# A decoder layer on eight cores: attention engines in another order, three blocks joined into one, norms by tile

**Profile.** How to read it: one execution, slowest core, us unless ns; L and a number is a source line. 1 busy time by engine, 2 the same in 40 slices (tenths; PEclk the granted TensorE clock), 3 DMA queues, 4 the chain that set the end, 5 groups by cost and what they waited for, 6 DMA issues and landing times. The chain is left out here.

```text
span 445.2 us, 6773 instructions; the slowest of 8 cores (442.7 to 445.2 us)
## 1 busy us (share of the span) xinstructions
PE 415.5 (93%) x2443; PEld 352.7 (79%) x2443; DVE 256.6 (58%) x654; ACT 261.6 (59%) x589; POOL 230.0 (52%) x187
## 2 busy tenths in 40 slices
PE   8989889999999999999999978679999999999994
PEld 4668678888888888888887646349999999999993
DVE  4685466565766657655665678776734434433335
ACT  5477975876858677687675238645535535535110
POOL 0184645354464544644310023429999989889200
PEclk9999999999999999999999998999999999999998
DMA  8898210121201111010000069400546836740001
GB/s 210 218 322 267 77 50 15 60 66 61 61 6 64 61 58 50 1 60 0 1 2 0 1 166 316 181 2 1 185 106 182 250 130 189 192 174 14 1 0 49
DMA packets 21250, 42.87 MB, mean 96 GB/s; under 512 B 1888, under 2 KB 4320, under 8 KB 21216
## 3 DMA queue, kind: packets, MB, share of 16 engines
q1 hardware_dynamic: 21216, 42.43, 31.2%
HBM read 41.90 MB, written 0.52 MB: 95 GB/s over the span
## 5 line engine op out<-in xcount | busy, mean ns | idle before, releaser
L247 POOL TENSOR_TENSOR vo_w_low<-vo_w,vo_hi 128x640 fp32r<-128x640 f32 x16 | 25.2, 1573 | 75.4 <-ACT vo_hi L241 75.4
L1545 ACT ACTIVATE silu<-bank 128x256 f32<-128x256 f32 x32 | 12.2, 380 | 66.3 <-PE bank L107 66.3
L760 ACT ACTIVATE probs<-probs,neg_max 128x256 f32<-128x256 f32 (+1 forms) x64 | 35.6, 557 | 22.6 <-DVE neg_max L856 22.3
L1635 DVE TENSOR_TENSOR bank<-bank,silu 128x256 f32<-128x256 f32 x32 | 13.8, 433 | 55.6 <-ACT silu L1545 55.3
L1673 POOL TENSOR_TENSOR expert_down_low<-expert_down,expert_down_hi 128x512 fp32r<-128x512 f32 x32 | 41.3, 1300 | 0.2 <-ACT expert_down_hi L1524 0.2
L1673 POOL TENSOR_TENSOR expert_gate_low<-expert_gate,expert_gate_hi 128x512 fp32r<-128x512 f32 x28 | 36.3, 1298 | 9.5 <-ACT expert_gate_hi L1524 5.3
L871 DVE TENSOR_TENSOR pt_lo<-bank,pt_hi 128x512 fp32r<-128x512 f32 (+1 forms) x64 | 28.3, 485 | 21.2 <-ACT pt_hi L775 20.9
L1673 POOL TENSOR_TENSOR expert_up_low<-expert_up,expert_up_hi 128x512 fp32r<-128x512 f32 x28 | 36.4, 1298 | 0.0
L105 PE MATMUL bank<-xt_hi,expert_up_hi 128*128 128x256 f32 x128 | 36.2, 283 | 0.0
L106 PE MATMUL bank<-xt_lo,expert_up_hi 128*128 128x256 f32 x128 | 36.2, 283 | 0.0
L107 PE MATMUL bank<-xt_hi,expert_up_low 128*128 128x256 f32 x128 | 36.2, 283 | 0.0
(11 more groups left out here) (323 smaller groups left out, 1349.3 us busy)
## 6 DMA issues: line engine op xcount, KB each, us to landing
expert_gate<-in_w_g SPq DMA_DIRECT2D x8, 1024.0 KB, 8.1
expert_up<-in_w_u SPq DMA_DIRECT2D x8, 1024.0 KB, 10.6
expert_down<-in_w_d SPq DMA_DIRECT2D x8, 1024.0 KB, 5.8
vo_w<-in_vo_w SPq DMA_DIRECT2D x8, 640.0 KB, 4.1
qk_w<-in_qk_w SPq DMA_DIRECT2D x8, 512.0 KB, 4.0
rope_w<-in_rope_w SPq DMA_DIRECT2D x8, 192.0 KB, 5.2
x_t<-in_x_t SPq DMA_DIRECT2D x4, 256.0 KB, 6.1
wa<-in_w_a SPq DMA_DIRECT2D x4, 256.0 KB, 6.5
```

What stands on the lines that cost most here:

```text
L247: nc.gpsimd.tensor_tensor(g.vo_lo[j // 2 % 2][:, j % 2], g.vo_w[j // 2 % 2][:, j % 2], g.vo_hi[:, j % 2].bitcast(F32), ALU.subtract).then_ ...
L760: last = nc.scalar.activation(row, row, ACT.Exp, scale=-1.0, bias=neg_max[:, j % 2, q:q + 1], accum_out=row_sum[:, j % 2, q:q + 1])
L1545: nc.scalar.activation(silu[:, f % 2, :], gate_up[f][:, 0:T], ACT.Silu).then_inc(silu_ready, 1)
L1635: nc.vector.tensor_tensor(h, gate_up[f][:, T:], silu[:, f % 2, :], ALU.mult).then_inc(h_ready, 1)
```

**Starting point.**

| what | value |
|---|---|
| time, median of 3 runs | 447.32 us (446.47 to 460.83) |
| the profiled execution: time, span | 447.11 us, 445.2 us |
| TensorE busy | 415.5 us, 93% |
| ScalarE, VectorE, GpSimd busy | 261.6, 256.6, 230.0 us |
| DMA | 42.87 MB, mean 96 GB/s |

**Reference program.**

```python
def attention(h):                                  # 16 heads, NOPE 128, ROPE 64, VD 128
    q = rmsnorm(h @ q_a_w.T, q_a_ln_w) @ q_b_w.T
    ckv_full = h @ kv_a_w.T
    kv = rmsnorm(ckv_full[..., :128], kv_a_ln_w) @ kv_b_w.T
    # rotary parts of q and of the shared key, causal softmax
    probs = softmax(where(causal, einsum('bhqd,bhkd->bhqk', query, key) * SCALE, -inf))
    return einsum('bhqk,bhkd->bhqd', probs, v).reshape(B, S, H * VD) @ o_w.T
def smooth_quant_linear(x, w):
    s = sqrt(max(amax_x, EPS) / max(amax_w, EPS))  # by column
    x_q, w_q = round_and_clip(x / s / x_scale), round_and_clip(w * s / w_scale)
    return x_q @ w_q.T * x_scale * w_scale.T
def quant_expert(x):
    gate, up = split(smooth_quant_linear(x, gate_up), 2)
    return smooth_quant_linear(silu(gate) * up, down)
def experts(x):
    weights = golden_weights(x, Wr, temperature)   # a zone of the sigmoid, else the top two
    h = silu(einsum('btd,edf->betf', x, Wg)) * einsum('btd,edf->betf', x, Wu)
    return einsum('bte,betd->btd', weights, einsum('betf,efd->betd', h, Wd))
x = layernorm(x + attention(x))
x = layernorm(x + quant_expert(x))
x = layernorm(x + experts(x))
```

**Modification.** Order of the attention steps, one block, norms and lowering.

In attention, the output fold of head 0 is made in the opening, key 2 goes ahead of the turn and mix of head 0 in slot 1, and in slot 16 an output product goes behind the first turn. VectorE lowers the last turn of a head before the key in even slots. ScalarE rounds the weights of heads 2 and 3 directly behind the keys of slots 0 and 1, and rounds the other weights of odd slots behind the output fold; GpSimd makes the rotary part of head pair 1 earlier and in another order.

The three phases become lists of functions that run behind one another in a single block. Tiles of the later phases lie over tiles of attention; expert 1's gate and up weights are fetched there as soon as the last reader of those tiles is done, and ScalarE rounds them in other places. In the first norm ScalarE applies three rows and VectorE one. The last gated tile of the quantised pair is multiplied by VectorE. In the second and third norm the two tiles are signalled singly, one normalised by VectorE and the other by ScalarE; GpSimd's lowering for the experts waits for the second norm. The inverse of the weight maxima moves from the first norm into attention.

The core of the diff, with changes of indentation left out:

```diff
     if odd:
-        steps += [ ("out", p - 1, 0), ("turn", j - 1, (2,)), ("mix", j - 1), ("out", p - 1, 1),
-                  ("key", j + 1), ("out", p - 1, 2), ("fold_o", j)]
+        steps += [("out", p - 1, 0), ("turn", j - 1, (2,)), ("mix", j - 1), ("out", p - 1, 1), ("key", j + 1),
+                  ("out", p - 1, 2), ("fold_o", j)]
         if not p:
-            steps.insert(2, steps.pop(5))
+            steps.insert(2, steps.pop(6))
     else:
-        steps.insert(0, ("out", p - 2, 3))
+        steps.insert(1 if j >= H else 0, ("out", p - 2, 3))
...
-OPENING = [("rope", 0), ("query", 0), ("key", 0)]
+OPENING = [("rope", 0), ("query", 0), ("key", 0), ("fold_o", 0)]
...
+def load_expert(sp, g, io, e, i, name):
+    sp.dma_start(g.raw[e][i][:], io[name][e].rearrange("(k p) n -> p k n", p=P)).then_inc(g.expert_in[e][i], 16)
...
+        sp.wait_ge(g.front_mm, USE_AT["query", H - 1] + 1)
+        sp.wait_ge(rope_turned, NP)
+        load_expert(sp, g, io, 1, 0, "w_g")
...
+        def normalised_behind(j):
+            if j == 0:
+                return "key", []
+            if j == 1:
+                return "mix", []
+            return ("key", []) if j % 2 and j + 1 < H else ("turn", [(2,)])
+        def weights_behind(j):
+            if j == 0:
+                return "key", []
+            return ("fold_o", []) if j % 2 and j + 1 < H else ("mix", [])
...
+                if kind == "key" and j < 2:
+                    round_query_key(nc, act, g, j + 2)
+                if j < H and (kind, rest) == normalised_behind(j):
                     normalise(j)
+                if (kind, rest) == weights_behind(j):
...
+                    if 0 < j < H - 3:
+                        round_query_key(nc, act, g, j + 3)
...
-                        round_query_key(nc, act, g, 2)
-                    if kind == "key" and j + 3 < H:
-                        round_query_key(nc, act, g, j + 3)
...
+            steps = slot_steps(j)
+            if j and j % 2 == 0 and j + 1 < H:
+                last_turn = steps.index(("turn", j - 1, (2,)))
+                steps.insert(last_turn - 1, steps.pop(last_turn))
+            for kind, n, *rest in steps:
...
+        lower_query_key(nc, pool, g, 2)
+        rope(1)
         pool.wait_ge(val_hi_ready, 1)
         nc.gpsimd.tensor_tensor(g.val_lo[:], g.val[:], g.val_hi[:].bitcast(F32), ALU.subtract).then_inc(val_ready, 1)
-            lower_query_key(nc, pool, g, 2)
-            for j in range(H):
+        lower_value_out(nc, pool, g, 1)
+        lower_rope(1)
+        lower_query_key(nc, pool, g, 3)
+        for j in range(1, H):
...
-        SCALAR_ROWS = (1, 3)
+    SCALAR_ROWS = (1, 2, 3)
...
+        sp.wait_ge(g.front_mm, USE_AT["mix", H - 1] + 1)
+        load_expert(sp, g, io, 1, 1, "w_u")
+        sp.wait_ge(g.front_mm, len(USES))
+        for e, i, name in ((0, 2, "w_d"), (1, 2, "w_d"), (2, 0, "w_g"), (2, 1, "w_u"), (2, 2, "w_d")):
+            load_expert(sp, g, io, e, i, name)
...
+        EARLY_ROWS = (3, 1)
         for i, w, n, tiles in LINEARS:
+            round_expert_rows(i, range(EARLY_ROWS[i]))
             act.wait_ge(ratio_ready, i + 1)
             nc.scalar.activation(root[:, 0:n], ratio[:, 0:n], ACT.Sqrt).then_inc(root_ready, 1)
+            round_expert_rows(i, range(EARLY_ROWS[i], KD - i))
...
                 if i == 0:
-                    nc.scalar.activation(g.hi[1][0][:, KD - 1, :], g.raw[1][0][:, KD - 1, :],
-                                         ACT.Copy).then_inc(g.early_hi, 1)
...
+                    if t == 0:
+                        dve.wait_ge(silu_done, QB)
+                        nc.vector.tensor_tensor(gated[:, QB - 1, :], gated[:, QB - 1, :], hidden[:, QB - 1, INNER:],
+                                                ALU.mult).then_inc(last_gated, 1)
...
-            for t in range(QT):
-                norm.apply(nc, g.res[:, t, :], t)
+        norm.shifts(nc, (QT - 1,)).then_inc(shift_ready, 1)
+        norm.apply(nc, g.res[:, 0, :], 0).then_inc(g.tokens_normed[0], 1)
...
+        act.wait_ge(shift_ready, 2)
+        norm.apply_scalar(nc, g.res[:, QT - 1, :], QT - 1).then_inc(g.tokens_normed[1], 1)
...
+            if t == 0:
+                dve.wait_ge(x_mm, 1)
+                nc.vector.tensor_copy(x_hi[:, :, 0:P], turn_bank[0][:].rearrange("p (k n) -> p k n",
+                                                                                 k=KD)).then_inc(x_hi_first, 1)
...
+            if half == 0:
+                dve.wait_ge(root_ready, ROOTS + 1)
+                norm.begin_inverse(nc, chain, (0,))
...
+        norm.end_inverse(nc, chain, (0,))
+        norm.shifts(nc, (0,)).then_inc(shift_ready, 1)
+        dve.wait_ge(root_ready, ROOTS + 2)
+        norm.inverse(nc, chain, (QT - 1,))
+        norm.apply(nc, g.res[:, QT - 1, :], QT - 1).then_inc(normed, 1)
...
-            for t in range(QT):
-                sp.wait_ge(normed, t + 1)
+        for t in reversed(range(QT)):
+            sp.wait_ge(normed if t else normed_act, 1)
             sp.dma_start(io["out"][t * P:(t + 1) * P, :], g.res[:, t, :]).then_inc(out_done, 16)
...
+    def gpsimd(pool):
+        pool.wait_ge(g.tokens_normed[0], 1)
         for e, kind, f in lowered:
...
+        block = stack.enter_context(nc.Block())
+        @block.tensor
+        def _(pe):
+            for phase in (front, quant, golden):
+                phase[1](pe)
```

More of the change, by code:

```diff
@@ L100, in sb, with aliased, sem @@
         return tile
+    def aliased(self, name, shape, dtype):
+        at = self.at
+        return self.sb(name, shape), self.nc.alloc_sbuf_tensor_at(f"{name}_low", shape, dtype, offset=at)
+    def sem(self, name):
+        return self.stack.enter_context(self.nc.semaphore(name))
 def split_matmul(nc, out, w_hi, w_lo, x_hi, x_lo, start, stop):
@@ L143, in inverse, with begin_inverse @@
     def inverse(self, nc, chain, tiles):
+        self.begin_inverse(nc, chain, tiles)
+        self.end_inverse(nc, chain, tiles)
+    def begin_inverse(self, nc, chain, tiles):
         at = slice(tiles[0], tiles[-1] + 1)
@@ L148, in inverse, with end_inverse @@
         chain.link(nc.vector.scalar_tensor_tensor(n, r, -0.5, r, ALU.mult, ALU.mult))
+    def end_inverse(self, nc, chain, tiles):
+        at = slice(tiles[0], tiles[-1] + 1)
+        r, n = self.inv[:, at], self.t[:, at]
         chain.link(nc.vector.scalar_tensor_tensor(n, self.mean_var[:, at, 1], LN_EPS, n, ALU.add, ALU.mult))
@@ L1355, in golden_phase @@
-def golden_phase(nc, g, io):
+    under = nc.sbuf_base
+    wo_hi, wo_lo = (m.sb(f"wo_{k}", [P, 2, 2, D], F32R) for k in ("hi", "lo"))
+    q_hi, q_lo, k_hi, k_lo = (m.sb(k, [P, S], F32R) for k in ("q_hi", "q_lo", "k_hi", "k_lo"))
+    qr = m.sb("qr_stacked", [P, 2, 2, S], F32R)
+    rot, rot_swapped, kr_swapped = (m.sb(k, [P, S]) for k in ("qrot", "qrot_swapped", "krot_swapped"))
+    probs = m.sb("probs", [P, 2, sum(SEEN)])
+    neg_max, row_sum, row_inv = (m.sb(k, [P, 2, QB]) for k in ("neg_max", "row_sum", "row_inv"))
@@ new lines, in front_phase @@
+    pt_hi, pt_lo = (m.sb(f"pt_{k}", [P, sum(SEEN)], F32R) for k in ("hi", "lo"))
+    mix_hi, mix_lo = (m.sb(f"mix_{k}", [P, 2, 2, S], F32R) for k in ("hi", "lo"))
+    score, turned, first_cos = g.bank[0:3], g.bank[3:5], g.bank[3]
+    kr_read = m.sem("kr_read")
+    first = Latents(nc, g, io, m, under, kr_swapped, kr_read)
+    assert first.top <= nc.sbuf_base
+    score_mm, max_ready, exp_done = m.sem("score_mm"), m.sem("max_ready"), m.sem("exp_done")
+    inv_ready, probs_ready = m.sem("inv_ready"), m.sem("probs_ready")
@@ new lines, in score_at, with probs_at, pt_at, turned_at @@
+    def score_at(q):
+        bank, at = {1: (0, 0), 3: (1, 0), 2: (2, 0), 0: (2, 3 * P)}[q]
+        return score[bank][:, at:at + SEEN[q]]
+    def probs_at(j, q, start, size):
+        at = sum(SEEN[:q]) + start
+        return probs[:, j % 2, at:at + size]
+    def pt_at(x, k):
+        at = sum(S - i * P for i in range(k))
+        return x[:, at:at + S - k * P]
+    def turned_at(k):
+        bank, at = {0: (turned[0], 0), 1: (turned[1], 0), 3: (turned[1], 3 * P), 2: (score[0], 2 * P)}[k]
+        return bank[:, at:at + S - k * P]
@@ new lines, in front, with wo_at, mix_at, mixed @@
+    def front(use):
+        if use == ("rope", 0):
+            return g.bank[1]
+        return g.front[USE_AT[use] % FRONT_BANKS]
+    def wo_at(x, j):
+        return x[:, j // 2 % 2, j % 2, :]
+    def mix_at(x, j):
+        return x[:, j // 2 % 2, j % 2, :].rearrange("p (s t i) -> p s t i", s=SHARE, t=QB)
+    def mixed(j):
+        return front(("mix", j))[:].rearrange("p (t s i) -> p s t i", s=SHARE, t=QB)
+    def sync(sp):
+        first.sync(sp)
+        for p in range(2, NP + 1):
+            if p < NP:
+                sp.wait_ge(g.front_mm, USE_AT["rope", p - 2] + 1)
+                sp.dma_start(g.rope_w[p % 2][:], io["rope_w"][p]).then_inc(g.rope_in[p % 2], 16)
+            if p > 2:
```

(252 more changed lines are left out.)

1791 lines of the change are left out of this document (766 added, 1025 removed).

**Forecast.** TensorE was taken as the bound, busy 415.5 of 445.2 us, so only idle time and seams could be won. 447.3 - 4.9 (attention) - 1.8 (seams) = 440.6 us; allowing for moved waits, 441.0 us, range 437.5 to 445.0.

**Outcome.** New time over old: 0.9776, so faster.

The changed kernel took 436.91 us (436.12 us the fastest) against 447.16 us, 10.2 us less; the ratio is 0.9776, with a 95% interval of 0.976 to 0.9792. One of four executions of each kernel was slowed, to 453.80 us for the changed one and to 460.83 us for the one before, and the ratio leaves these out. The profiled execution's span fell from 445.2 to 434.8 us.

A forecast was written before the change was run, and what follows sets the result against it.

The forecast's parts named there:

- Waits for lowered probabilities: Attention: lowering the last turn before the key and moving one output product behind a turn saves about 1.3 of 4.6 us.
- Waits for lowered query weights: Attention: rounding and lowering query weights of heads 2 and 3 earlier removes TensorE's whole wait for them, 2.1 us.
- Waits for keys: Attention: head 0's output fold in the opening and key 2 before the first mix fill idle time, saving about 1.5 us.
- Seams: Serial stretches at block borders, the SiLU table load and the expert stage: together about 1.8 us less.
- The first border: First block border, between attention and the first norm: VectorE's 0.57 us there goes.
- At the experts: Expert stage, where TensorE waits 1.32 us for the border and 0.74 us for rounded tokens: splitting two tiles returns about 0.7 us.
- The SiLU table load: Rounding expert 1 no longer delays this load by 0.64 us; some 0.5 us of that reaches the transposes.
- The end: End of the kernel: no gain, since the two output transfers are still issued one behind the other in 0.83 us.
- The other side: Attention: keys lowered behind the turn hold next scores 0.7 us or more in 15 heads; time near 451 us.

**Why the prediction missed.**

The main cause of the 10.2 us is attention: in the median over the cores it became 8.5 us shorter, for the most part by idle time of TensorE, and 1.5 us left the seams. The prediction had 4.9 and 1.8 us. Its direction was right; the step that failed is the size of one term.

- **Waits for lowered probabilities, put at 1.3 us.** This is the miss. Slots 4 to 14 gave 3.45 us and the stretch from the last head's scores on 1.12 us, 4.6 us together. Two things were misjudged. The larger: the chain from TensorE over ScalarE and VectorE was taken as mostly fixed, without a reason for the share of 1.3 us. By the wait rows alone 3.6 of its 4.6 us went. In even slots 0.65 us of weight rounding on ScalarE and 0.68 us of key lowering on VectorE stood inside it. With the rounding alone put back, slots 10 and 12 lost 0.43 and 0.42 us of their gain again; with the key alone, 0.25 and 0.23 us; with both, 0.43 and 0.42 us. Slot 14, which rounds no such weights, lost its 0.23 us with the key. With the output product of slot 16 put back ahead of the turn the end lost 1.13 us. The smaller: the wait row was taken for the whole stall. It says 0.41 us in slot 8, where the two products start 0.68 us apart before and 0.11 us after, so 0.57 us was lost. The 128-column product before the stall is recorded with 0.27 us, while in an unstalled row its successor starts after 0.11 us; the difference hides in its record. In slots 4 to 14 the rows name 1.6 us of such waits, and 3.45 us went. The Trainium skill's "Perfetto Trace Analysis", section "Summary: the profiler window per engine type", says that the end of a TensorE instruction in the profile is an estimate; the trace fits it, as that record is 0.27 us long whether the next product starts after 0.11 or after 0.68 us.
- **Waits for lowered query weights, 2.1 us counted as gone.** Right: no such wait is left in the trace.
- **Waits for keys, 1.5 us counted.** Right in size for that row, which fell from 2.2 to 0.7 us. Slots 0 to 2, where both of these terms act, gave 3.76 us in the median against 3.6 us counted, and that closeness is luck: by the rows some 1.1 us of waits for probabilities went there too, and a wait came that was not forecast, 1.5 us on all cores ahead of the scores of head 2. On three cores the granted clock fell behind it, to 0.66 over 5 us, and the three slots gave only 2.2 us. The scores wait for the rotary part of the queries: ScalarE rounds it from 46.51 us on, and GpSimd lowers it until 49.88 us. In the kernel before this chain ended at 51.59 us, ahead of the scores at 52.16 us, and bounded nothing; now TensorE is there first. No run put the orders of slots 0 to 2 back, so what they gave is read from the two traces alone.
- **Seams, 1.8 us counted.** About right in size, 1.5 us, but one reason is not. The first border gave 0.60 us (0.57 counted); in three blocks again, with all else as changed, 0.53 us of it came back, and attention did not change. At the experts 0.61 us went (0.7 counted), but the prediction had it from splitting the two tiles of the norm over two engines. With the three blocks back and the tiles still split, all of it came back; what went is the border, as TensorE's wait there fell from 1.32 to 0.69 us, and the wait for the rounded tokens stayed at 0.73 us. That this term came near is luck. The SiLU table load (0.5 counted) begins 0.53 us behind the quantised pair's first product where it began 1.44 us behind it, and the stretch to the second scale's rows fell by 0.31 us; no run shows how much of that is the load.
- **The end, nothing.** Right up to the issue of the output: 3.02 us from the end of the last product to the first transfer's issue before, 3.01 us after. From the second issue to the span's end the median fell from 2.6 to 2.3 us, which was not forecast and which no run explains.
- **The other side, keys late for the next scores, 10 us and more.** It did not come: in slot 8 the lowered key is done at 141.39 us, and the next scores begin at 144.50 us. It was also counted too often, in 15 heads; the new order stands in seven slots, so 0.7 us in each would be about 5 us.

About 1.1 us of slots 6, 8 and 10 is not explained by a run. VectorE's column maxima put back changed nothing (slot 10 was 0.43 us longer than in the changed kernel with the maxima, ScalarE's rounding and VectorE's key put back, and 0.43 us with the latter two alone). In the kernel before ScalarE rounds the fold 2.12 us into every even slot from 4 to 12, and 0.57 us into it after; only in slots 6, 8 and 10 do the column maxima stand behind that late fold, and there the first exponentials come 1.0 us later than in slots 4 and 12. The two together are a likely cause that was only read. At full clock the runs gave back 2.2 us of the 4.6 us: slots 10, 12 and 14 and the end. Slots 4, 6 and 8 were run at the lower clock alone, where ScalarE's rounding put back cost about 0.18 us in each.

**What to carry to other kernels.**

Measure a stall of a pipelined engine by the distance between the starts of the same two instructions, with and without it; the idle time in the wait rows can be half of it (1.6 of 3.45 us here). Then look in the queues of the engines along the chain: work that nobody needs yet, ahead of work that is waited for, can cost much of its length in each round (here 0.42 of 0.65 us), and moving it cost nothing here. Where two engines of one chain each have such work, taking away one of the two may return little or nothing, for the longer one decides: with both in place a slot lost 0.43 us, with ScalarE's alone as much, with VectorE's alone 0.25 us. And a term that comes out right may hide two errors: rerun it with its reason put back before you trust it.

**What the runs showed of the hardware.**

The new wait in attention cost some cores twice. Its row names VectorE, but the last rotary part of the queries, from GpSimd, ends at 49.88 us, and the scores follow:

```profile
48.61 1.27 POOL L1012 TENSOR_TENSOR qr_stacked<-qrot,qr_stacked 64x512 fp32r<-64x512 f32 x1
...
49.98 0.55 PE L113 MATMUL bank<-k_hi,q_hi 128*128 128x256 f32 x1 [1.55 <-DVE mix_lo L870]
```

The stretch behind it in core 1 and then in core 3 (us, busy us of each engine, granted clock, DMA share, GB/s):

```profile
49.00:54.00 5.00, 4.02 (x14) 3.57 (x15) 1.71 (x5) 3.88 (x9) 4.63 (x4) 0.66 0.38 134
```

```profile
49.00:54.00 5.00, 4.51 (x30) 4.29 (x31) 2.51 (x9) 4.41 (x11) 4.63 (x5) 1.00 0.39 130
```

With the same wait of 1.5 us, cores 0, 1 and 4 were granted the lower level, 1.2 GHz, for a while: products of 512 columns start 0.43 us apart in place of 0.23 us, and slot 2 takes 13.33 us in place of 11.8 us. The other five kept 2.4 GHz there. The slowest core of the profiled execution is one of the three, so this wait costs it 3 us in all. Such stretches are no mark of the changed kernel: in the kernel before six of the eight cores had one, in the quantised pair or at the experts, where it cost cores 2 and 5 1.55 us each.

On the chips of the experiments the granted clock between 40 and 165 us was 0.80 to 0.81; products of 512 columns started 0.26 us apart. The change gained 7.1 us there in place of 10.2 us. The Trainium skill's "TensorE: Matmul & The Clock Gate", section "Seeing it yourself", tells of a peak-current limit that grants 13 of 16 pulses once three cores of a die run dense products. 13/16 is 0.81, as these traces have it; here it was lifted at about 170 us, while the cores went on: TensorE was busy for all of the 75 us from 170 to 245 us at 0.99. On the chip of the first runs the same products ran on all eight cores at 1.00, but for the stretches above.
